# A macaron block on one core: the router written out, four one-hot buffers, indices read in place, and two unread products in each router step

## The chip, the cores and the metric

One Trainium2 chip; the kernel runs on one of its cores. The metric is the device time of one execution in microseconds, the median of three runs. Traces come from one profiled execution each.

## The reference

32 sequences of 256 tokens, 128 channels: 8192 tokens. A macaron block, in float32:

```python
x = x + 0.5 * ffn(layernorm(x))      # mixture of experts
x = x + attention(layernorm(x))      # 16 heads of 8, masked by chunks of 64
x = x + 0.5 * ffn(layernorm(x))      # the same weights again

def ffn(x):                          # 4 groups of 2 experts, 128 -> 256 -> 128
    macro = top1(sigmoid(x @ macro_w))                  # one of the 4 groups
    micro = sigmoid(einsum('td,gde->tge', x, micro_w))  # both experts of each group, normalized
    w = macro * micro                                   # (t, 8), of which 2 are not zero
    h = silu(x @ gate_w[e]) * (x @ up_w[e])
    return sum_e w[e] * (h @ down_w[e])
```

## The kernel before, in words

The tokens are 64 tiles of 128, and the whole of x stays in SBUF as `rows` (128 partitions x 64 tiles x a row of 132: 128 channels, then mean, variance or its root, and two weights). Each engine has a program of its own (`block.sync`, `block.gpsimd`, `block.scalar`, `block.vector`, `block.tensor`), written by hand with semaphores; no planner orders anything. SyncE (SP) only issues DMAs. Loops on an engine are either unrolled in Python or `Fori` loops on the chip; `wait` and `wait_apart` (L382 to L391) are the waits inside them. The stages, in this order on every engine:

*Router* (to 66 us). 16 steps `q` of four tiles. VectorE takes the statistics (L845, L849), subtracts the mean (L854) and copies mean and variance into the rows (L857). It waits for the chunks of x: one chunk is two steps, chunks 1 to 3 are waited for together and then 4 to 7 (L862 to L864). TensorE transposes the four tiles (L1193), ScalarE evacuates them (L653), TensorE multiplies by the router's 12 columns (L1199), ScalarE evacuates the logits (L656). GpSimd in the meantime makes constants (L495 to L514, masks L519 to L525) and fills the unused rows of the attention's stacks `q_stack`, `k_stack` and `v_aug` by memsets (L532 to L537). Then ScalarE rounds the two weights of the FFN to their high halves (L737, `gate_hi`, `up_hi`) and GpSimd subtracts to get the low halves (L542); VectorE computes 1/sqrt (`rsqrt`, L828) and scales the logits (L876).

*Sort* (`sort(r)`, r = 0 for the first FFN and 1 for the second). VectorE picks the group of each token and its two weights (L892 to L915), SP stores `rows` to DRAM as the table to gather from (`store_rows`), VectorE computes the token's place in an order by groups (L922 to L941). Then 16 one-hot steps of four tiles: VectorE compares `iota` with the slot number (272 columns, 68 per tile) and with the place in the slot (512 columns) (L950); ScalarE multiplies the slot one-hots by the partition number (L674), GpSimd by the tile number (L550); TensorE multiplies them (L1223) and accumulates the inverse permutation, from which VectorE makes `ids`, the tokens of each slot (L970 to L973). There are two buffers of one-hots.

*FFN* (`ffn(r)`). 68 slots of 128 tokens of one group. GpSimd gathers a slot's rows by an indirect DMA (L571), eight slots ahead, in a ring of 12, and scatters the result (L578); before each gather it copies the slot's column of `ids` into `slot_ids` (L569) and waits for the copy. VectorE normalizes (L984) and splits the transposed rows into high and low halves; TensorE computes gate and up (L1247 ff.), ScalarE silu (L694), VectorE the products (L1036), TensorE transposes (L1258) and multiplies down (L1293); VectorE adds the input (L1043), the last step of a slot. The first slots are written out on all engines, then comes a `Fori` loop over 12 slots, and the end is written out again.

*Attention* (402 to 912 us), then `sort(1)` and `ffn(1)`.

## Time and profile before

| | |
|---|---|
| median of 3 runs | 1214.04 us (1211.17 to 1217.37) |
| the profiled execution | 1210.27 us |
| its span in the trace | 1208.4 us |
| TensorE busy | 975.4 us, 81% of the span |
| VectorE | 860.5 us, 71% |
| ScalarE | 508.1 us, 42% |
| GpSimd | 503.0 us, 42% |
| chain that ended last | PE 25%, issue 25%, DVE 19%, POOL 18%, DMA 5%, ACT 3% |

The engines are PE (TensorE), PEld (its weight loads), DVE (VectorE), ACT (ScalarE), POOL (GpSimd) and SP. The span is the time from the first to the last recorded instruction; 1.9 us lie around it. A share of busy time is an average over four kinds of stages, each with another limit, so it says little on its own. The chain that ended last is followed back from the end, at each step to what released it; "issue" is time in which an engine waited for nothing that the profile shows. Buffers that share one piece of memory carry one name in the trace: `prob` is also the gate weights' raw copy, `slot_rows` and the one-hots, `norm_space` also `xn`, `xnT` and `slot_out`, `ffn_space` also the one-hots times numbers, `pv_s` also `onehot` and `place`.

### The profile page before, as it was taken

The numbers are of one execution on the slowest core, as the hardware profiler recorded it, in microseconds if no ns is written. First come the engines' busy times: TensorE is split into PE (matmuls) and PEld (weight loads), VectorE is DVE, ScalarE is ACT, GpSimd is POOL, SyncE is SP. The second block draws the span as 40 slices with busy tenths as digits, with TensorE's granted clock in tenths as the row PEclk, the third lists the DMA queues.
The fourth block names the chain that finished last, engine by engine and source line by source line (L and its number), as shares of the span: only waits on it lengthen the run. The fifth ranks groups of instructions, "written<-read, shape, count | busy, mean of one in ns | idle before, by whom it ended". The sixth has DMA issues, their size and how long they took to land.

```text
span 1208.4 us, 30053 instructions
## 1 busy us (share of the span) xinstructions
PE 975.4 (81%) x8156; PEld 722.0 (60%) x8221; DVE 860.5 (71%) x4056; ACT 508.1 (42%) x1137; POOL 503.0 (42%) x626
## 2 busy tenths in 40 slices
PE   2823899999864799989898999999882399989996
PEld 2811787767651466666666666666661178766774
DVE  7987666556545788888888889888857756545553
ACT  1223333333321366656565665666561233333332
POOL 8135666666643222212222222222000566666664
PEclk9999999999985799999999999999996589999999
DMA  8014111111118443433333333444302311111110
GB/s 254 0 49 97 39 38 38 40 37 39 36 48 216 111 109 102 106 102 91 101 96 100 90 99 93 106 107 107 81 3 65 84 39 38 36 34 39 37 39 21
DMA packets 77504, 89.67 MB, mean 74 GB/s; under 512 B 9276, under 2 KB 68292, under 8 KB 72416
## 3 DMA queue, kind: packets, MB, share of 16 engines
q1 hardware_dynamic: 68704, 71.46, 22.9%
q0 software_dynamic: 8704, 17.13, 5.3%
q8 instruction: 36, 0.59, 0.2%
q14 instruction: 60, 0.49, 0.1%
HBM read 58.88 MB, written 30.22 MB: 74 GB/s over the span
## 4 chain that ended last, share of the span: by engine, by line
PE 25%; issue 25%; DVE 19%; POOL 18%; DMA 5%; ACT 3%; POOLq 2%; SPq 1%; DVEq 1%; ACTq 0%
DVE bank L1070 6%; POOL prob L571 5%; POOL out L578 5%; POOL x L578 5%; DVE maxs L1070 3%; PE bank L1317 3%; PE bank L1385 3%; DMA q_stack<-negmaxT 3%; PE bank L1342 3%; POOL slot_ids L569 2%; PE bank L1361 2%; DVE prob L950 2%; PE bank L1368 2%; PE bank L1199 2%; PE bank L1347 1%
## 5 line engine op out<-in xcount | busy, mean ns | idle before, releaser
L1070 DVE CUSTOM_DVE_ANT_0 bank<-bank,mask_qk 128x256 f32<-128x256 f32 (+1 forms) x1024 | 331.2, 390 | 73.7 <-PE bank L1342 44.1
L763 ACT ACTIVATE prob<-bank 128x512 f32<-128x512 f32 x384 | 223.1, 601 | 80.1 <-PE bank L1361 61.7
L690 ACT COPY ffn_space<-bank 128x256 f32<-128x256 f32 x272 | 88.0, 376 | 289.9 <-PE bank L1258 289.9
L571 POOL DMA_INDIRECT prob<-token_rows,slot_ids x136 | 142.5, 1048 | 120.8 <-POOL slot_ids L569 70.1
L1036 DVE SCALAR_TENSOR_TENSOR ffn_space<-ffn_space,prob,bank 128x256 f32<-128x256 f32 x272 | 117.3, 473 | 55.3 <-ACT ffn_space L694 54.0
L1293 PE MATMUL bank<-down_s,ffn_space 128*128 x1088 | 152.3, 283 | 1.3 <-ACT ffn_space L690 1.3
L984 DVE TENSOR_SCALAR norm_space<-prob 128x128 f32<-128x128 f32 x136 | 48.8, 359 | 141.8 <-DMA prob<-token_rows,slot_ids 139.7
L1070 DVE DVE_READ_ACCUMULATOR2_ANT maxs<- 128x1 f32 x1024 | 143.3, 140 | 0.0
L1293 PEld LDWEIGHTS bank<-down_s,ffn_space 128*128 128x128 f32 x1088 | 131.9, 191 | 15.7 <-issue 7.4
L1342 PE MATMUL bank<-k_stack,q_stack 96*128 96x256 bf16 x512 | 96.4, 281 | 15.3 <-DMA k_stack<-qk_parts 9.5
L1258 PE MATMUL bank<-ident,ffn_space 128*128 128x128 f32 x544 | 86.1, 281 | 23.0 <-DVE ffn_space L1036 21.6
L1361 PE MATMUL bank<-q_stack,k_stack 98*128 98x256 bf16 x512 | 99.2, 275 | 0.0
L1258 PEld LDWEIGHTS bank<-ident,ffn_space 128*128 128x128 f32 x544 | 61.3, 141 | 61.1 <-issue 40.8
L694 ACT ACTIVATE ffn_space<-bank 128x512 f32<-128x512 f32 x136 | 83.7, 615 | 32.6 <-PE bank L1249 32.6
L612 POOL TENSOR_TENSOR rows<-rows,bo_s 128x512 f32 (+1 forms) x16 | 20.4, 1276 | 169.6 <-DVE norm_space L1057 169.6
L601 POOL CAST ffn_space<-ffn_space 128x512 bf16<-128x512 f32 x30 | 18.3, 610 | 171.1 <-ACT ffn_space L705 128.2
L1385 PE MATMUL bank<-prob,v_aug 128*32 128x256 f32 x1024 | 81.0, 388 | 0.0
L550 POOL TENSOR_TENSOR ffn_space<-prob,tile_no 128x272 bf16<-128x272 bf16 x32 | 26.3, 824 | 130.9 <-DVE prob L950 130.9
L578 POOL DMA_INDIRECT x<-norm_space,slot_ids x68 | 69.0, 1015 | 26.8 <-issue 19.2
L1357 PE MATMUL bank<-mask_kq,identb 128*128 128x256 bf16 x256 | 71.1, 278 | 11.2 <-DMA q_stack<-negmaxT 10.9
L578 POOL DMA_INDIRECT out<-norm_space,slot_ids x68 | 69.0, 1015 | 26.1 <-issue 19.5
L1247 PE MATMUL bank<-gate_hi,snT_hi 128*128 x136 | 66.4, 488 | 5.2 <-DVE snT_lo L996 2.7
(189 smaller groups left out, 2074.1 us busy)
## 6 DMA issues: line engine op xcount, KB each, us to landing
q_stack<-qk_parts SPq DMA_DIRECT2D x32, 576.0 KB
k_stack<-qk_parts SPq DMA_DIRECT2D x96, 192.0 KB
qk_parts<-ffn_space SPq DMA_DIRECT2D x64, 192.0 KB, 2.4
token_rows<-rows SPq DMA_DIRECT2D x16, 528.0 KB, 8.4
rows<-x SPq DMA_DIRECT2D x8, 520.0 KB, 7.2
rows<-in_x SPq DMA_DIRECT2D x8, 512.0 KB, 7.2
prob<-token_rows,slot_ids POOLq DMA_INDIRECT x136, 2.6
x<-norm_space,slot_ids POOLq DMA_INDIRECT x68, 2.4
```

What stands on the lines that cost most here:

```text
L571: g.indirect_dma_start(slot_rows[:, u, :], None, row_dram[r][:, :], bass.IndirectOffsetOnAxis(ap=slot_ids[:, u:u + 1], axis=0), bounds_che ...
L578: g.indirect_dma_start(FFN_DST[r][:, :], bass.IndirectOffsetOnAxis(ap=slot_ids[:, u:u + 1], axis=0), slot_out[:, u, 0:FFN_COLS[r]], None, ...
L690: s_.copy(hidT[:, 1 - w, cols], HT[1 - w][:, cols]).then_inc(f_hTs, 1)
L694: s_.activation(silu[:, w, :], GATE[w][:, :], ACT.Silu).then_inc(f_silu, 1)
L763: s_.activation(dst, src[:, :], ACT.Exp).then_inc(st_free, 1)
L1036: ins = v_.scalar_tensor_tensor(hid[:, w, h], silu[:, w, h], slot_rows[:, u, W0 + e:W0 + e + 1], UP[w][:, h], ALU.mult, ALU.mult)
L1070: ins = v_.tensor_tensor_reduce(src[:, j * keys:(j + 1) * keys], src[:, j * keys:(j + 1) * keys], mask_qk[:, 0:keys], 1.0, LEAST, ALU.add, ...
L1258: ins = t_.transpose(HT[1 - w][:, c * P:(c + 1) * P], hid[:, 1 - w, c * P:(c + 1) * P], ident[:, :])
L1293: ins = t_.matmul(Y[:, 0:C], hidT[:, 1 - w, c * P:(c + 1) * P], down_s[:, bass.ds(before + c * P, P)], start=(c == 0), stop=(c == FCH - 1))
L1342: ins = t_.matmul(dst[:, j * SEQ:(j + 1) * SEQ], q_stack[r][0:KMAX, u, h, 0:P], k_stack[r][0:KMAX, u, h, :], start=True, stop=True)
L1361: ins = t_.matmul(both[:, j, :], k_stack[r][0:KROWS, u, h, P:SEQ], q_stack[r][0:KROWS, u, h, :], start=False, stop=(j == 1), skip_group_ch ...
L1385: t_.matmul(dst[:, 0:SEQ], v_aug[:, 2 * u + 1, h, :], prob1[:, h % 8, :], start=(k == 0), stop=False, skip_group_check=True)
```

## The change

- Router: VectorE's program is written out and waits for one chunk of x at a time. The subtraction of the mean goes to ScalarE (tiles 0 to 2 of a step, with the sign turned, which ScalarE turns back when it evacuates the logits) and GpSimd (tile 3). `mv` has two buffers. The semaphore `r_xn` becomes two.
- TensorE: after the logits of each step, two products of `identb` with 512 columns of itself into bank 7, which nothing reads.
- GpSimd: constants are made between the router's steps. The stacks are filled by 12 DMAs on SP's queue (`fill_stacks`), behind the first `store_rows` and released by the last one-hot step; the ones in `v_aug` are set after the first FFN.
- Weights: `gate_hi` and `gate_lo` are made by VectorE ahead of the scaling of the logits, `up_hi` by ScalarE behind its router, `up_lo` by VectorE after `sort(0)`. `gate_lo` waits until both high halves are there.
- Sort: the one-hots have the tile as their innermost index, the numbers that they are compared with and multiplied by are bf16, and there are four buffers, in `k_stack[1]`.
- FFN: the indirect DMAs read their indices in `ids` itself; GpSimd's loop is written out; `slot_rows` is cleared ahead of the wait for the indices.

```diff
@@ router on GpSimd, ScalarE, VectorE, TensorE
+            def router():
+                def body(i, w):
+                    q = 2 * i + w
+                    wait_apart(pool, r_stats, 2 * q + 2)
+                    if not known(q) or q > 1:
+                        wait_apart(pool, r_xnT, q - 1)
+                    k = 3
+                    g.tensor_tensor(xn[:, w, k, :], mv[:, w, k, 0:1].to_broadcast([P, C]), tile(rows, 4 * q + k, 0, C),
+                                    ALU.subtract).then_inc(r_xn[1], 1)
...
+                def centre(q, w):
+                    act.wait_ge(r_stats, 2 * q + 2)
+                    wait(act, r_xnT, q - 1)
+                    for k in range(3):
+                        ins = s_.activation(xn[:, w, k, :], tile(rows, 4 * q + k, 0, C), ACT.Identity,
+                                            bias=mv[:, w, k, 0:1], scale=-1.0)
+                    ins.then_inc(r_xn[0], 1)
...
-                    wait(dve, r_xnT, q - 1)
-                    dve.wait_ge(r_stats, 3 * q + 2)
-                    for k in range(4):
-                        ins = v_.tensor_scalar(xn[:, w, k, :], tile(rows, 4 * q + k, 0, C), mv[:, k, 0:1], None,
-                                               ALU.subtract)
-                    ins.then_inc(r_xn, 1)
...
+                for i in range(NT // 8):
+                    dve.wait_ge(x_in[i], 16)
+                    for w in range(2):
+                        body(i, w)
...
                             ins = t_.matmul(LOG_BANK[1 - w][:, k * NLOG:(k + 1) * NLOG], xnT[:, 1 - w, k * P:(k + 1) * P],
                                             wr_s[:, :], start=True, stop=True)
                         ins.then_inc(r_log, 1)
+                        for k in range(2):
+                            t_.matmul(bank[7][:, :], identb[:, :], identb[:, :].unsqueeze(1).to_broadcast([P, 4, P]),
+                                      start=True, stop=True)
@@ weights
-            for k, (raw, hi, lo) in enumerate(((gate_raw, gate_hi, gate_lo), (up_raw, up_hi, up_lo))):
-                pool.wait_ge(weights_hi, k + 1)
-                g.tensor_tensor(lo[:, :], raw, hi[:, :].bitcast(F32), ALU.subtract).then_inc(weights_lo, 1)
...
+                rsqrt(rows[:, :, RSTD], rows[:, :, RSTD], NT)
+                dve.wait_ge(w_gate, 16)
+                v_.tensor_copy(gate_hi[:, :], gate_raw).then_inc(weights_hi, 1)
+                dve.wait_ge(weights_hi, 2)
+                v_.tensor_tensor(gate_lo[:, :], gate_raw, gate_hi[:, :].bitcast(F32), ALU.subtract).then_inc(weights_lo, 1)
                 scale_logits(r_log_s, NT // 4)
@@ fills
-                for stack, some, value in ((q_stack[r], slice(64, KMAX), 0.0), (k_stack[r], slice(64, KMAX), 0.0),
-                                           (k_stack[r], slice(KMAX, KROWS), TWO_BF16_ONES)):
-                    pairs = stack[some, :, :, :].rearrange("p u h t -> p (u h t)").bitcast(F32)
-                    step(g.memset(pairs, value))
...
+            def fill_stacks():
+                sp.wait_ge(inv_used, STEPS)
+                sp.wait_ge(fill_ready, 1)
+                zeros = v_aug[64:KMAX, :, :, :].rearrange("p k h c -> p (k h c)")
+                for r in range(2):
+                    for stack in (q_stack[r], k_stack[r]):
+                        for u in range(2):
+                            sp.dma_start(stack[64:KMAX, u, :, :].rearrange("p h t -> p (h t)").bitcast(F32),
+                                         zeros).then_inc(stacks_ready, 16)
...
@@ one-hots
-                        v_.tensor_tensor(hot_[:, INV * w:INV * (w + 1), :],
-                                               iota[:, 0:width].unsqueeze(1).to_broadcast([P, INV, width]),
-                                               where_[:, bass.ds(INV * step_, INV)].unsqueeze(2).to_broadcast(
-                                                   [P, INV, width]), ALU.is_equal).then_inc(ready, 1)
+                        v_.tensor_tensor(hot_[:, w, :, :], iota[:, 0:width, :],
+                                         where_[:, bass.ds(INV * step_, INV)].unsqueeze(1).to_broadcast(
+                                             [P, width, INV]), ALU.is_equal).then_inc(ready, 1)
...
-                    g.tensor_tensor(slot_num[:, mine, 1, :], slot_hot[:, mine, :],
-                                    tile_no[:, bass.ds(INV * step_, INV)].unsqueeze(2).to_broadcast([P, INV, SLOTS]),
+                    g.tensor_tensor(slot_num[:, w, 1, :, :], slot_hot[:, w, :, :],
+                                    tile_no[:, bass.ds(INV * step_, INV)].unsqueeze(1).to_broadcast([P, SLOTS, INV]),
                                     ALU.mult).then_inc(inv_tile, 1)
@@ FFN on GpSimd
-                        g.tensor_copy(slot_ids[:, u:u + 1], ids[:, bass.ds(s, 1)]).then_inc(id_step, 1)
-                        wait_apart(pool, id_step, r * SLOTS + s + 1)
                         g.indirect_dma_start(slot_rows[:, u, :], None, row_dram[r][:, :],
-                                             bass.IndirectOffsetOnAxis(ap=slot_ids[:, u:u + 1], axis=0),
+                                             bass.IndirectOffsetOnAxis(ap=ids[:, s:s + 1], axis=0),
                                              bounds_check=TOK - 1, oob_is_err=False).then_inc(f_load[u], 16)
...
-                pool.wait_ge(inv_ids, r + 1)
-                pool.wait_ge(weights_lo, 2)
-
-                step(g.memset(slot_rows[:, :, :], 0.0))
+                pool.wait_ge(weights_lo, 1)
+                step(g.memset(slot_rows[:, :, :], 0.0))
+                pool.wait_ge(inv_ids, r + 1)
                 pool.wait_ge(rows_out, 16 * 8 * (r + 1))
```

How the order on the engines changes, at three places. In each row stand the line, the operation and its sizes, and in brackets the semaphores that it waits for.

VectorE between the router and the sort, before (L838 is the last step of 1/sqrt, L876 the scaling of the logits, L892 the first step of the sort; `router_logits_sbuf` counts ScalarE's evacuations of logits):

```order
L838 SCALAR_TENSOR_TENSOR rows<-ln_t,ln_y 128x64 [waits ln_step]
L876 TENSOR_TENSOR logits<-logits,rows 128x768 [waits router_logits_sbuf,ln_step]
L892 TENSOR_REDUCE r_max<-logits 128x64 [waits const_done,ln_step]
L893 TENSOR_TENSOR prob<-logits,r_max 128x256 [waits route_step]
L895 TENSOR_TENSOR prob<-prob,group_no 128x256 [waits route_step]
```

And after the change:

```order
L890 SCALAR_TENSOR_TENSOR rows<-ln_t,ln_y 128x64 [waits ln_step]
L916 CAST gate_hi<-prob 128x2048 [waits gate_weights_in,ln_step]
L918 TENSOR_TENSOR gate_lo<-prob,gate_hi 128x2048 [waits weights_hi]
L928 TENSOR_TENSOR logits<-logits,rows 128x768 [waits router_logits_sbuf]
L944 TENSOR_REDUCE r_max<-logits 128x64 [waits const_done,ln_step]
L945 TENSOR_TENSOR prob<-logits,r_max 128x256 [waits route_step]
L947 TENSOR_TENSOR prob<-prob,group_no 128x256 [waits route_step]
```

1/sqrt is now followed by the two operations on the gate weights, and the second waits for `weights_hi`, which ScalarE also raises, with `up_hi`; the scaling of the logits stands behind it.

GpSimd at the start of the FFN and in its first slots, before (`slot_out_ready` is raised by VectorE when a slot's result is there):

```order
L586 MEMSET prob 128x1584 [waits weights_lo,inverse_ids]
L569 COPY slot_ids<-ids 128x1 [waits rows_out,const_step]
L571 DMA prob<-token_rows,slot_ids 128x132 [waits slot_ids_copied]
L569 COPY slot_ids<-ids 128x1
L571 DMA prob<-token_rows,slot_ids 128x132 [waits slot_ids_copied]
...
L578 DMA x<-norm_space,slot_ids 8192x130 [waits slot_out_ready]
L569 COPY slot_ids<-ids 128x1
L571 DMA prob<-token_rows,slot_ids 128x132 [waits slot_ids_copied]
```

And after the change:

```order
L624 MEMSET prob 128x1584 [waits weights_lo]
L611 DMA prob<-token_rows,ids 128x132 [waits rows_out,inverse_ids,const_step]
L611 DMA prob<-token_rows,ids 128x132 x7
L618 DMA x<-norm_space,ids 8192x130 [waits slot_out_ready]
L611 DMA prob<-token_rows,ids 128x132
...
L611 DMA prob<-token_rows,ids 128x132 [waits slot_scattered4]
L618 DMA x<-norm_space,ids 8192x130 [waits slot_out_ready]
```

The memset has lost its wait for the indices, and each gather and scatter stands by itself: the copies and the waits for them are gone.

TensorE in two of the router's steps, before (L1193 are the transposes, L1199 the products for the logits):

```order
L1193 MATMUL bank<-ident,norm_space 128x128 [waits router_xnT_sbuf,router_xn]
L1193 MATMUL bank<-ident,norm_space 128x128 x3
L1199 MATMUL bank<-wr_s,norm_space 128x12 [waits router_logits_sbuf,router_xnT_sbuf]
L1199 MATMUL bank<-wr_s,norm_space 128x12 x3
L1207 REGISTER_ALU
```

And after the change:

```order
L1248 MATMUL bank<-ident,norm_space 128x128 [waits router_xnT_sbuf,router_xn1,router_xn0]
L1248 MATMUL bank<-ident,norm_space 128x128 x3
L1254 MATMUL bank<-wr_s,norm_space 128x12 [waits router_logits_sbuf,router_xnT_sbuf]
L1254 MATMUL bank<-wr_s,norm_space 128x12 x3
L1258 MATMUL bank<-identb 128x512 x2
L1265 REGISTER_ALU
```

The transposes wait for two semaphores, one of ScalarE and one of GpSimd, and two products of 512 columns follow the logits of each step.

## Rows read from the trace of the kernel before

**Rows 1.** Timeline, router (start us, us, engine, line, operation, out<-in, count, [idle<-releaser]).
```profile
12.84 5.08 DVE L854 TENSOR_SCALAR norm_space<-rows,mv 128x128 f32 x4
14.23 7.14 POOL L532 MEMSET k_stack<- 32x4096 f32 x2
```

**Rows 2.** Timeline of TensorE, router, transposes of two successive steps.
```profile
39.59 1.09 PE L1193 MATMUL bank<-ident,norm_space 128*128 128x128 f32 x4
...
42.04 1.09 PE L1193 MATMUL bank<-ident,norm_space 128*128 128x128 f32 x4
```

**Rows 3.** Timeline of TensorE in the FFN: two products of 512 columns, then transposes.
```profile
125.62 0.63 PE L1247 MATMUL bank<-up_hi,snT_hi 128*128 x1
126.05 0.63 PE L1248 MATMUL bank<-up_lo,snT_hi 128*128 x1
...
245.53 0.65 PE L1258 MATMUL bank<-ident,ffn_space 128*128 128x128 f32 x4
```

**Rows 4.** Windows of the router (window, PE busy us, PE busy (count), PEclk, DMA, GB/s).
```profile
40.00:60.00 20.00, 20.00 (x100) 1.00 0.00 0
```

**Rows 5.** Timeline, end of the router and head of both sorts.
```profile
66.11 1.90 ACT L737 CAST gate_hi<-prob 128x2048 fp32r<-128x2048 f32 x1
66.32 0.96 DVE L876 TENSOR_TENSOR logits<-logits,rows 128x768 f32<-128x768 f32 x1 [3.66 <-ACT logits L656]
...
68.10 4.50 POOL L542 TENSOR_TENSOR gate_lo<-prob,gate_hi 128x2048 fp32r<-128x2048 f32 x1 [33.32 <-ACT gate_hi L737]
68.23 4.65 DVE L895 TENSOR_TENSOR prob<-prob,group_no 128x256 f32<-128x256 f32 x1
...
73.37 4.32 DVE L897 TENSOR_TENSOR pv_s<-group_no,r_min 128x256 f32<-128x256 f32 x1
...
920.50 0.42 DVE L895 TENSOR_TENSOR prob<-prob,group_no 128x256 f32<-128x256 f32 x1
```

**Rows 6.** Timeline of VectorE in the attention, the cast of 512 columns to bf16.
```profile
370.61 0.43 DVE L1138 CAST ffn_space<-ffn_space 128x512 bf16<-128x512 f32 x1 [2.52 <-ACT ffn_space L705]
```

**Rows 7.** Timeline, two one-hot steps.
```profile
109.79 0.68 DVE L950 TENSOR_TENSOR prob<-iota,pos_in 128x512 bf16<-128x512 bf16 x1
...
110.13 0.84 POOL L550 TENSOR_TENSOR ffn_space<-prob,tile_no 128x272 bf16<-128x272 bf16 x1 [0.56 <-DVE prob L950]
110.44 0.82 DVE L950 TENSOR_TENSOR prob<-iota,pos_slot 128x272 bf16<-128x272 bf16 x1
...
111.19 0.68 DVE L950 TENSOR_TENSOR prob<-iota,pos_in 128x512 bf16<-128x512 bf16 x1
```

**Rows 8.** Timeline, from the indices to the first gather.
```profile
114.49 1.42 POOL L586 MEMSET prob<- 128x1584 f32 x1 [2.13 <-DVE ids L973]
...
117.17 1.25 POOL L571 DMA_INDIRECT prob<-token_rows,slot_ids  x1 [1.01 <-issue]
```

**Rows 9.** Timeline of GpSimd in the FFN, one slot.
```profile
242.91 1.02 POOL L578 DMA_INDIRECT x<-norm_space,slot_ids  x1 [0.30 <-issue]
243.93 0.20 POOL L569 COPY slot_ids<-ids 128x1 int32 x1
244.98 1.05 POOL L571 DMA_INDIRECT prob<-token_rows,slot_ids  x1 [0.85 <-DVE norm_space L1007]
```

**Rows 10.** Timeline of VectorE in the first FFN, last step of a slot.
```profile
130.81 0.28 DVE L1043 TENSOR_TENSOR norm_space<-prob,bank 128x128 f32<-128x128 f32 x1
...
148.23 0.28 DVE L1043 TENSOR_TENSOR norm_space<-prob,bank 128x128 f32<-128x128 f32 x1
...
153.01 0.29 DVE L1043 TENSOR_TENSOR norm_space<-prob,bank 128x128 f32<-128x128 f32 x1 [0.88 <-PE bank L1293]
...
177.03 0.28 DVE L1043 TENSOR_TENSOR norm_space<-prob,bank 128x128 f32<-128x128 f32 x1
...
354.30 0.29 DVE L1043 TENSOR_TENSOR norm_space<-prob,bank 128x128 f32<-128x128 f32 x1 [1.59 <-PE bank L1293]
```

**Rows 11.** Page, part 6: DMA issues (KB each, median us from issue to landing).
```profile
token_rows<-rows SPq DMA_DIRECT2D x16, 528.0 KB, 8.4
```

233 lines of the change are left out of this document (135 added, 98 removed).

## The prediction

> **What bounds the kernel now.** The clock first. Four transposes of one tile group take 1.09 us on TensorE in the router [rows 2] and 0.65 in the FFN [rows 3]; the page's clock column prints full speed from the start, since no change is recorded before 127 us, so here the durations tell the level: the router runs at the lower one (1.2 GHz), the FFN at the upper (2.4 GHz). Then the stages, each by what its engines wait for.
>
> *Router, to 66 us.* Up to some 34 us VectorE's subtraction of the mean waits for GpSimd's large memsets: the four small operations that begin at 12.84 are drawn out over 5.08 us, until GpSimd's next memset is through [rows 1]. After that TensorE runs without a gap (20.00 of 20 us busy [rows 4]) at 2.45 us a step of four tiles (transposes 39.59 to 42.04 [rows 2]). So the first half is held by GpSimd's memsets, the second by TensorE at its lower level.
>
> *Sort's head.* ScalarE rounds both weights (1.90 each) when the logits are out, and GpSimd subtracts them for 4.5 us each; in that time VectorE's products of 256 columns take 4.65 and 4.32 us, where the same line takes 0.42 in the second sort [rows 5]. The two engines exclude each other.
>
> *One-hot steps.* A step of four tiles lasts 1.40 us (109.79 to 111.19): VectorE's 512-column compare 0.68, then GpSimd's product (it ends at 110.97, 0.50 after the compare), then the 272-column compare (ends at 111.26, 0.29 after the product), less 0.07 of overlap [rows 7]. It is the same exclusion again.
>
> *FFN.* GpSimd's chain per slot is scatter 1.02, copy of the indices 0.20, a wait of 0.85, gather 1.05, a wait of 0.30: 3.42 us [rows 9]. The last VectorE step of a slot falls 2.90 apart where GpSimd has slots in hand (130.81 to 148.23, six slots) and 3.00 in the loop (153.01 to 177.03, eight slots); at a loop's edge it is 4.78 (148.23 to 153.01); over the whole of the first FFN, 68 slots take 223.5 us from 130.81 to 354.30, so GpSimd's chain sets the pace of most of it [rows 10]. Attention (402 to 912 us) is not touched but for where its constants are made.
>
> **The router, part by part.** Three chunks of x no longer have to be in before step 2, and no such memset stands in VectorE's way: step 2's transposes start near 12.8 us, where VectorE only began its drawn-out subtraction for it [rows 1]. VectorE loses its subtraction, ScalarE gains three of the four tiles and GpSimd one; since TensorE was full at 2.45 us a step, VectorE with the subtraction was under that, and I take ScalarE, which had two evacuations a step, as under 3.2. GpSimd's constants now stand between steps; the largest of them is v_aug's memset, hidden by a step of 3.2 us, and if that cover were short it costs at most its excess once. So TensorE bounds all of it. It gets two products of 512 bf16 columns more. Their price: the nearest rows are products of 512 columns issued one behind the other, 0.63 us long at a spacing of 0.43 (125.62 to 126.05) at the lower level [rows 3]. Lower bound nothing (if they fell into gaps that the step before shows none of), upper bound 2 x 0.63; I take 2 x 0.43 less 0.1 for weight loads that they cover, since the engine is full and pipelined. A step is then 3.2 us (bounds 2.45 and 3.7). Step 15 starts at 12.8 + 13 x 3.2 = 54.4 us; its transposes, evacuation and the last logits bring ScalarE's last logits to about 59.5, where before it was at 66.1, when its rounding begins [rows 5]: 6.6 us sooner.
>
> **A new wait takes most of that.** VectorE now makes gate_lo, ahead of the scaling of the logits, and it waits until both high halves are there, the second of which ScalarE rounds only after its last logits. ScalarE's 1.90 [rows 5] brings it to 61.4. The subtraction of 2048 columns on VectorE: 256 columns take 0.42, 768 take 0.96 [rows 5], so 1.05 ns a column and 2.3 us in all. The logits are scaled at about 63.8 instead of 66.32 [rows 5]: **-2.5**. Behind the waiting gate_lo the whole sort is queued on VectorE; nothing else waits for it.
>
> **Sort's head.** GpSimd's two subtractions are gone, so 4.65 falls to 0.42 and 4.32 to about 0.6: **-8.0**. up_lo is made by VectorE after sort(0), 2.3 us, while the first gather is issued and lands and VectorE has nothing else: nothing.
>
> **One-hot steps.** The tile index is now innermost, both compares read and write packed runs of four bf16. The trace has no such compare. The bounds are the present 0.68 for 512 columns and 0.43, the cast to bf16 of 128 x 512 elements [rows 6], which is the nearest row at the doubled rate; I take 0.43, and 0.15 for the compare of 272 columns, because all three operands are now bf16 and packed. GpSimd's product I leave at 0.50. 0.43 + 0.50 + 0.15 - 0.07 = 1.0 us a step, 0.4 less, 16 steps: **-6.4** in each sort (bounds 0 and -6.4). Four buffers instead of two take away a wait for TensorE that is seldom the last one; nothing for it. The stores of the routed rows (issued from 84 us, 8.4 to land [rows 11]) move forward with the sort and stay hidden.
>
> **FFN's start.** Between the indices and the first gather lie today a memset of 1.42, the copy, and the wait: the gather stands at 117.17, 2.7 us after the indices [rows 8]. Now the memset is ahead of the wait and there is no copy; about 0.85 is left, as in the cycle [rows 9], with up to 0.7 of collision of the memset with VectorE, and the second gather comes 0.75 sooner: **-2.1**. In the first FFN the twelve fills (2.1 MB on SP's queue, released by the last one-hot) go out at just this time. From nothing to the 8.4 us that a 528 KB store takes to land among its like [rows 11] against 2.8 for a gather alone, so 0 to 5.6; I take 2.0, as the gather has its own queue and shares only the engines: **-0.1** there. The fill's other readers (the ones in v_aug, the attention) come 250 us later.
> The exclusion decides one more thing here, up_lo against the gather. By the Trainium skill (SBUF — State Buffer, "SBUF: two separate sides") the port pair of VectorE and GpSimd is locked for a whole instruction, and a DMA that GpSimd issues starves while it is locked; the trace agrees on the first half by the 4.65 of [rows 5]. By the second half the first gather would wait for up_lo's end, 2.3 us instead of 0.85, and the sum would be 1.5 higher.
>
> **FFN's pace.** Without copy and its wait GpSimd needs 1.02 + 0.30 + 1.05 + 0.30 = 2.67 us a slot, below what the compute chain takes. So the other engines set it: 18 intervals in written-out stretches at 2.91, 44 in loops at 3.00, five edges at 4.8, together 208.4 against 223.5: **-15.1**, and **-14.5** in the second FFN (222.9 before). The edges may shrink, as GpSimd's part of them is now written out: between 0 and 5 x 1.8 = 9 us less in each FFN. I keep them, since VectorE, ScalarE and TensorE still loop.
>
> **The sum.** -2.5 - 8.0 - 6.4 - 0.1 - 15.1 - 6.4 - 2.1 - 14.5 = -55.1. The profiled execution took 1210.27, so 1155.2 on its scale. The median of the runs stands 3.8 above it; I forecast **1159** for the median.
>
> **Rivals.**
> (a) *The products lift the clock in the router*, 0.17. At the upper level the 3.2 us would be 1.6 (transposes 0.65 for 1.09 [rows 2, 3]), and the other engines, each with work of nearly that length, make it about 1.9. 13 x (3.2 - 1.9) = -17, giving 1142. For it: they add 0.86 us of work of a dense kind to every step. Against it: TensorE was busy for 20.00 of 20 us in the router and stayed at the lower level [rows 2, 4], so being busy did not suffice. The Trainium skill (TensorE: Matmul & The Clock Gate, "Part 1: The HAM clock gate") has the slow level as the resting state, which sustained matmul activity releases; by that rule the result would be 1142, and its remark in Part 4 that a transpose does not count as busy in the same way would explain why [rows 4] shows none.
> (b) *The one-hots do not run at the doubled rate*, 0.11: the runs are only four long and one operand is broadcast. Both sorts keep 1.40 a step: +12.8, giving 1172. The type and packing speak against it; a broadcast inside speaks for it.
> (c) *The first FFN starts late*, 0.08: fills and up_lo together cost the upper bound, +3.6 and +1.5, with an edge or so: 1164.
> (d) *Slower than before: GpSimd pays for every short run*, 0.02. Its product of one-hots now walks 68 runs of four with the tile numbers repeated, and it stands in the chain of every one-hot step. The forecast leads by 55 us in 32 steps, 1.7 us a step, so it decides from an operation of 2.2 us, 25 ns a run over today's 0.50; at 60 ns a run a step is 5.1 us and the time 1290. Nothing shows such a price: the same operation today has four runs and 272 elements in 0.50.
> (e) *The change does not do what it says*, 0.02: the order shows the products on TensorE and no copy on GpSimd, so only something off the order is left, such as a wait in the FFN that takes the place of the copy's. Then the FFNs keep 223.5 and 222.9 and the time is 1159 + 29.6 = 1189.
>
> **How the numbers follow.** The forecast has 0.60. Its own bounds: router step 2.45 or 3.7 (-10 or +6), FFN edges (down to -18), one-hots (+12.8). The range 1139 to 1174 takes in (a), (b) and (c), and leaves out (d), (e) and the outer tails. A measurement of this kernel can tell 0.5%, 6 us, from no change. Faster by more: all but (d) and a trace of (e), 0.97; within: 0.01; slower: 0.02.
>
> **What would show it.** Right: transposes of 1.09 and a step of 3.2 us through the router; VectorE idle ahead of gate_lo with ScalarE's up_hi as its releaser, and the scaling of the logits near 64 us; 0.42 and 0.6 for the two products in sort(0); one-hot steps of 1.0; gathers and scatters of GpSimd that wait for slots instead of for themselves; 208 us for an FFN. Wrong: transposes of 0.65 before 55 us (a), a 512-column compare of 0.68 (b), a first gather that lands over 5 us after its issue (c), a GpSimd product over 2 us (d), FFN slots still 3.4 apart (e).

## The result

The changed kernel takes 1177.08 us (median of 4 runs, 1174.58 to 1181.62) where the kernel before took 1215.22 beside it: a ratio of 0.969, with a 95% interval of 0.965 to 0.974. That is 38 us faster. I had forecast 1159, a gain of 55, with a range of 1139 to 1174: the direction is right, the size is not, and the time lies outside the range. The profiled execution took 1175.71, 34.6 less than the 1210.27 of before.

### The profile page after: what moved, and what is told of

Its sections match the earlier page's. It is cut to its first block, busy times and chain, and to the rows that moved or that the text cites. A ratio compares the mean times of both kernels' runs of the same rounds, so it can differ in the third digit from the quotient of the medians.

```text
span 1174.0 us, 28943 instructions
## 1 busy us (share of the span) xinstructions
PE 978.5 (83%) x8188; PEld 735.5 (63%) x8253; DVE 820.1 (70%) x3995; ACT 522.4 (44%) x1184; POOL 449.8 (38%) x499
## 4 chain that ended last, share of the span: by engine, by line
PE 60%; DVE 19%; issue 9%; DMA 5%; ACT 3%; SPq 1%; DVEq 1%; ACTq 0%; POOL 0%; POOLq 0%
PE bank L1352 11%; DVE bank L1122 7%; PE bank L1306 6%; PE bank L1308 5%; PE bank L1307 5%; PE bank L1317 5%; PE bank L1444 3%; DVE maxs L1122 3%; PE bank L1376 3%; DMA q_stack<-negmaxT 3%; PE bank L1401 3%; PE bank L1420 2%; PE bank L1427 2%; PE bank L1254 2%; DVE k_stack L1003 2%
## 5 line engine op out<-in xcount | busy, mean ns | idle before, releaser
L611 POOL DMA_INDIRECT prob<-token_rows,ids x136 | 140.1, 1030 | 48.1 <-issue 44.3
L1122 DVE DVE_READ_ACCUMULATOR2_ANT maxs<- 128x1 f32 x1024 | 144.4, 141 | 17.7 <-issue 17.7
L1401 PE MATMUL bank<-k_stack,q_stack 96*128 96x256 bf16 x512 | 97.6, 284 | 35.8 <-DVE maxs L1122 23.9
L618 POOL DMA_INDIRECT x<-norm_space,ids x68 | 68.9, 1013 | 63.3 <-DVE norm_space L1059 39.2
L618 POOL DMA_INDIRECT out<-norm_space,ids x68 | 68.9, 1013 | 61.2 <-DVE norm_space L1095 30.7
L1317 PE MATMUL bank<-ident,ffn_space 128*128 128x128 f32 x544 | 82.7, 274 | 5.8 <-DVE ffn_space L1088 5.7
L1317 PEld LDWEIGHTS bank<-ident,ffn_space 128*128 128x128 f32 x544 | 64.8, 141 | 28.0 <-issue 12.4
L1401 PEld LDWEIGHTS bank<-k_stack,q_stack 96*128 96x128 bf16 x512 | 45.2, 100 | 55.8 <-DVE maxs L1122 36.3
L595 POOL TENSOR_TENSOR k_stack<-k_stack,tile_no 128x272 bf16<-128x272 bf16 x32 | 24.9, 797 | 135.7 <-DVE k_stack L1003 135.7
```

Source lines behind the costliest of these rows:

```text
L611: g.indirect_dma_start(slot_rows[:, u, :], None, row_dram[r][:, :], bass.IndirectOffsetOnAxis(ap=ids[:, s:s + 1], axis=0), bounds_check=TO ...
L618: g.indirect_dma_start(FFN_DST[r][:, :], bass.IndirectOffsetOnAxis(ap=ids[:, s:s + 1], axis=0), slot_out[:, u, 0:FFN_COLS[r]], None, bound ...
L1122: ins = v_.tensor_tensor_reduce(src[:, j * keys:(j + 1) * keys], src[:, j * keys:(j + 1) * keys], mask_qk[:, 0:keys], 1.0, LEAST, ALU.add, ...
L1317: ins = t_.transpose(HT[1 - w][:, c * P:(c + 1) * P], hid[:, 1 - w, c * P:(c + 1) * P], ident[:, :])
L1401: ins = t_.matmul(dst[:, j * SEQ:(j + 1) * SEQ], q_stack[r][0:KMAX, u, h, 0:P], k_stack[r][0:KMAX, u, h, :], start=True, stop=True)
```

## The profile after

First the place of the loss. The table divides both executions by the starts of VectorE's rows (scaling of the logits, first and last one-hot compare, first normalization, first and last addition of a slot) and of ScalarE's evacuations of the transposes in the attention (first to 16th); "forecast" is the prediction's term.

| stretch, us | before | after | change | forecast |
|---|---|---|---|---|
| start to scaling of the logits | 66.3 | 63.1 | -3.2 | -2.5 |
| to the first one-hot | 23.5 | 15.5 | -8.0 | -8.0 |
| one-hots of sort(0), first to last compare | 21.4 | 14.6 | -6.8 | -6.4 |
| to the end of the first slot | 19.6 | 20.1 | +0.5 | -0.1 |
| FFN(0), 67 intervals | 223.5 | 207.0 | -16.5 | -15.1 |
| to the attention's first transposes | 12.8 | 12.5 | -0.3 | 0 |
| **attention, first to 16th pair** | **454.3** | **480.2** | **+25.9** | **0** |
| to the second scaling | 97.3 | 96.3 | -1.0 | 0 |
| to the first one-hot | 15.5 | 15.9 | +0.4 | 0 |
| one-hots of sort(1) | 21.3 | 14.6 | -6.7 | -6.4 |
| to the end of the first slot | 20.1 | 17.4 | -2.8 | -2.1 |
| FFN(1) | 222.9 | 206.9 | -16.0 | -14.5 |

Every stretch that the change touches came out within 1.5 us of its term, together 5 us better than the sum. The stretch that it does not touch lost 26. Each column is one execution, and small differences in it mean little: in the twelve kernels here that have this code (the changed one and eleven of the experiments), the first slot of the first FFN takes 19.8 to 22.3 us and that of the second 17.4 to 19.2.

The router, in the timeline of TensorE: the transposes stand 3.22 us apart (31.27 to 34.49) at 1.06 us for four, the lower clock, about as [rows 2] had them (1.09); the two products take 1.01 with their overlap.

```profile
31.27 1.06 PE L1248 MATMUL bank<-ident,norm_space 128*128 128x128 f32 x4
...
33.69 1.01 PE L1258 MATMUL bank<-identb 128*128 128x512 bf16 x2
34.49 1.06 PE L1248 MATMUL bank<-ident,norm_space 128*128 128x128 f32 x4
```

The end of the router, in the timeline of all engines. VectorE waits 10.78 us ahead of gate_lo for ScalarE's up_hi, and the logits, complete at 59.05, are scaled at 63.08. The two operations of [rows 5] at 68.23 and 73.37 now take 0.42 and 0.59.

```profile
58.94 1.89 ACT L785 CAST up_hi<-ffn_space 128x2048 fp32r<-128x2048 f32 x1
...
60.87 2.29 DVE L918 TENSOR_TENSOR gate_lo<-prob,gate_hi 128x2048 fp32r<-128x2048 f32 x1 [10.78 <-ACT up_hi L785]
63.08 0.95 DVE L928 TENSOR_TENSOR logits<-logits,rows 128x768 f32<-128x768 f32 x1
...
64.97 0.42 DVE L947 TENSOR_TENSOR prob<-prob,group_no 128x256 f32<-128x256 f32 x1
...
65.89 0.59 DVE L949 TENSOR_TENSOR pv_s<-group_no,r_min 128x256 f32<-128x256 f32 x1
```

Two one-hot steps, in the same view: the 512-column compare of a first step takes 0.86 with GpSimd's product in its way, that of a second 0.41, and 1.98 us for two steps (83.10 to 85.08) instead of 2.80 [rows 7].

```profile
83.10 0.29 DVE L1003 TENSOR_TENSOR k_stack<-iota,pos_slot 128x272 bf16<-128x272 bf16 x1
83.11 1.56 POOL L595 TENSOR_TENSOR k_stack<-k_stack,tile_no 128x272 bf16<-128x272 bf16 x2 [0.42 <-DVE k_stack L1003]
83.31 0.86 DVE L1003 TENSOR_TENSOR k_stack<-iota,pos_in 128x512 bf16<-128x512 bf16 x1
...
85.08 0.28 DVE L1003 TENSOR_TENSOR k_stack<-iota,pos_slot 128x272 bf16<-128x272 bf16 x1
```

The start of the FFN, in the same view: the gather stands 1.0 us after the indices (97.16) instead of 2.7 [rows 8], but its issue takes 2.37 us beside VectorE's up_lo (97.08 to 99.36) instead of 1.25, and the first normalization comes 5.6 us after its begin instead of 2.8. Of these 2.8 us more, 1.1 are the longer issue and 1.6 the way from the issue's end to the normalization (100.49 to 103.67, 3.2 us instead of 1.6), in which the fills are under way; in the second FFN, which has neither, the issue takes 1.10 and the way 1.6.

```profile
98.12 2.37 POOL L611 DMA_INDIRECT prob<-token_rows,ids  x1 [2.15 <-issue]
...
103.67 0.35 DVE L1036 TENSOR_SCALAR norm_space<-prob 128x128 f32<-128x128 f32 x1 [4.31 <-DMA prob<-token_rows,ids]
```

The FFN, in the timeline of GpSimd: the copy is gone, and the next gather follows 0.31 after the scatter, 2.95 us a slot instead of the 3.42 of [rows 9]. The 0.60 to 0.64 ahead of a scatter are marked "issue", but the slots set them: in the first FFN nearly every scatter starts 1.7 to 2.0 us after VectorE's last step of its slot has ended, where in the kernel before it comes 4 to 8 us after it for most of them. GpSimd now waits for slots.

```profile
230.77 1.02 POOL L618 DMA_INDIRECT x<-norm_space,ids  x1 [0.64 <-issue]
232.09 1.02 POOL L611 DMA_INDIRECT prob<-token_rows,ids  x1 [0.31 <-issue]
233.72 1.02 POOL L618 DMA_INDIRECT x<-norm_space,ids  x1 [0.60 <-issue]
```

Now the attention. The waits of VectorE in it (us in total, times, longest) have one row that the kernel before does not have at all, of 17.7 us in four waits: "issue" is time for which the profile shows no event that is waited for. The same view of the kernel before stands under it; its three waits at the loop's branch are in both.

```profile
DVE maxs L1122 <- issue: 17.7, 4, 4.9
DVE bank L1122 <- issue: 9.4, 3, 3.2
```

```profile
DVE bank L1070 <- issue: 9.3, 3, 3.1
```

One of the four, in the timeline: VectorE stops between an instruction and the one that reads its accumulator, two parts of one maximum. TensorE, which waits for the maxima, stops with it for 5.0 us, and (windows: PE busy, granted clock) then works for some 5 us at the lower clock.

```profile
498.98 0.43 DVE L1122 CUSTOM_DVE_ANT_0 bank<-bank,mask_qk 128x256 f32<-128x256 f32 x1
...
503.97 0.08 DVE L1122 DVE_READ_ACCUMULATOR2_ANT maxs<- 128x1 f32 x1 [4.57 <-issue]
...
504.59 0.61 PE L1401 MATMUL bank<-k_stack,q_stack 96*128 96x256 bf16 x2 [5.02 <-DVE maxs L1122]
```

```profile
494.00:499.00 5.00, 4.23 (x59) 1.00 0.31 84
499.00:504.00 5.00, 0.57 (x5) 0.90 0.77 174
504.00:509.00 5.00, 4.19 (x23) 0.50 0.51 136
509.00:514.00 5.00, 5.00 (x46) 0.91 0.30 90
```

The other three are at 575.98 (4.27), 645.80 (3.99) and 715.89 (4.86): the same instruction in each of the four passes of VectorE's loop over the attention. The passes are 6.5 us longer than before on the mean (25.9 over four). Between two parts of one operation no semaphore stands, which makes the code itself the suspect. The granted clock falls behind all four stops (lower level from 503.0, 574.7, 646.4 and 714.7, for 23.9 us together), while it is full through the same stretch of the kernel before:

```profile
411.00:868.00 457.00, 416.90 (x4710) 1.00 0.39 101
```

## The experiments

Every kernel below is compared with the kernel before on its own chip; where a kernel has 54 more instructions, `pad54` is the one to hold it against, by the ratios, since the two may have run on different chips. "Attention" is the row of the table above. Without a second stop it takes 451.0 to 456.8 us in the kernels below.

### pad54 and bpad74: where the code lies

Waits that are already met are added ahead of VectorE's attention, two to an instruction. They change nothing but the number of instructions ahead of the loop.

```diff
+                for _ in range(108):
+                    dve.wait_ge(x_in[0], 16)
                 dve.wait_ge(x1_in[0], 16)
```

> The changed kernel with 54 more instructions on VectorE (waits that are already met) ahead of the attention, where VectorE waits 7 us for x. Its loop in the attention then begins at the same count of VectorE instructions as in the kernel before (1131 instead of 1077). Theory A, the place of the loop's code in VectorE's program decides whether loading it stops the engine a second time in each pass: the stops of 4 to 4.9 us between two instructions of one pair go, the attention is 14 to 18 us shorter, time near 1161. Rival B, the stop comes from the transfers that run at that moment, wherever the code stands: the stops stay, time 1177. Rival C, it is the new contents or places of buffers in the attention: 1177 too.

Measured: **1151.4** (1149.9 to 1153.8), ratio 0.953 (0.949 to 0.956). Attention 451.0 us instead of 480.2, 29 us less where 14 to 18 were expected, and VectorE's waits have no row for maxs any more, only the branch's:

```profile
DVE bank L1122 <- issue: 12.4, 4, 3.2
```

> The kernel before with 74 more VectorE instructions ahead of the attention, so that its loop begins at a count that differs from the changed kernel's 1077 by 128. Theory A with code loaded in pieces of 128 instructions: the second stop appears in the kernel before, some 15 us more, 1230. Theory A with pieces of 256: the loop lies in another way than in either kernel, and anything from 1215 to 1230 can come. Rivals B and C: 1215.

Measured: **1234.1** (1233.2 to 1234.6), ratio 1.020 (1.017 to 1.023), attention 478.0 us instead of 454.3. The stop of the changed kernel appears in the kernel before, in all four passes; one of them:

```profile
604.59 0.47 DVE L1070 CUSTOM_DVE_ANT_0 bank<-bank,mask_qk 128x256 f32<-128x256 f32 x1
609.22 0.08 DVE L1070 DVE_READ_ACCUMULATOR2_ANT maxs<- 128x1 f32 x1 [4.16 <-issue]
```

So 24 to 29 us of attention come and go with a number of instructions that do nothing. B and C fall: the transfers and buffers of `pad54` are those of the changed kernel, those of `bpad74` are those of before. The stops cost more than their 17.7 us. The granted clock, full in `pad54` where the changed kernel has its 23.9 us at the lower level, goes with the difference; no run separates the two.

The traces also hold the packets that carry code, so the suspect can be met directly. Part 3 of the changed kernel's page counts them (packets, MB, share):

```profile
q8 instruction: 36, 0.59, 0.2%
q14 instruction: 60, 0.48, 0.1%
```

By the DMA records of the traces, the packets of `q14` have 8192 bytes each, but for some small ones at the start, and those of `q8` 16384. In the changed kernel packets of `q14` end at 502.26, 574.32, 644.21 and 714.24, and VectorE goes on at 503.97, 575.98, 645.80 and 715.89, 1.59 to 1.71 us later. The stops at the branch end in the same way (packet 568.60, VectorE 570.22). In all 17 traces together VectorE has 74 waits of over 2 us for "issue" between 380 and 960 us, and every one ends 1.57 to 1.81 us after the end of such a packet. So a stop is a wait for code.

### pad110, pad182 and pad12: how it comes about

The same edit with 110, 182 and 12 instructions. In the built program (counting every instruction) the changed kernel's loop has 1077 of VectorE's instructions ahead of it and stops at its own 14th, the 1091st. Only the differences matter. An edge between two pieces stays where it is in the program, so 110 instructions more ahead of the loop bring it to the loop's 32nd instruction if pieces are 128 long (14 - 110 + 128), and to the 160th if they are 256 long.

> The changed kernel with 110 more VectorE instructions ahead of the attention. Theory A made exact: VectorE's code comes in pieces of 128 instructions; after the branch back, the piece behind the loop's first one is there only 5.8 us after the first instruction of the pass, wherever its edge lies. In the changed kernel the edge is at instruction 14 of the loop, reached after 1.4 us, so VectorE stops for 4.3; here it is at instruction 32, reached after 3.1 us: a stop of 2.6 us in each of four passes, between the two statistics' ends and the next maxima, attention 451 + 0.6 x 29 = 468, time near 1168. If only the loop as a whole has to lie right (rival A2), it is either 1151 or 1177.

Measured: 1168.7 (1164.6 to 1176.5), attention 469.5. The stop has moved to where the count with 128 says, between the loop's 31st and 33rd instruction (the 32nd is a wait, which no row shows), and has become shorter; the four last 2.99, 2.53, 3.36 and 2.28:

```profile
567.53 0.43 DVE L1122 CUSTOM_DVE_ANT_0 bank<-bank,mask_qk 128x256 f32<-128x256 f32 x1 [3.08 <-issue]
...
573.34 0.25 DVE L1168 BATCH_NORM_AGGREGATE mv<-stats 128x2 f32<-128x6 f32 x2 [2.53 <-issue]
```

> The changed kernel with 54 + 128 = 182 more VectorE instructions ahead of the attention. If VectorE's code comes in pieces of 128, the first edge is at instruction 88 of the loop, as with 54 more: no second stop, attention 451 to 455 us, time 1151 and a few us for the waits themselves (the gap before the attention has 7 us of room), up to 1156. If the pieces are 256, the edge is elsewhere and the attention takes 455 to 480.

Measured: 1161.3 (1159.2 to 1164.9), attention 456.8 and no second stop. That is what pieces of 128 ask for, but, other than the expectation has it, it does not tell them from pieces of 256: 14 - 182 + 256 is the loop's 88th instruction either way. What tells them apart is `pad110`, and `bpad74`, where the edge would be at the loop's 142nd instruction with 256, and the stop is at the 14th. The total is above the expectation because 182 instructions of waits take 11 us ahead of the attention (23.5 us from the last addition to the first transposes, instead of 12.4), more than the gap has room for.

> The changed kernel with 12 more VectorE instructions ahead of the attention, so that the edge is at instruction 2 of the loop, ahead of the first maxima. If the next piece arrives 5.8 us after the first instruction of a pass, whatever stands there, the stop becomes one with the 3.1 us at the branch and lasts 5.8 - 0 longer than without it (8 to 9 us in all), attention 451 + 5.8/4.4 x 29 = 489, time 1187. If the piece behind the branch is asked for together with the next where the edge is this near, only 3.1 us stand there: 1151.

Measured: 1177.9 (1173.4 to 1181.0), attention 481.0. The two stops have become one, of 9.37, 8.22, 8.21 and 9.18 us at the branch:

```profile
574.38 0.43 DVE L1122 CUSTOM_DVE_ANT_0 bank<-bank,mask_qk 128x256 f32<-128x256 f32 x1 [8.22 <-issue]
```

The stop is as long as expected (8 to 9), the attention is 8 us shorter than expected: a longer stop at the branch does not cost in proportion, and what one costs beyond its length I did not settle.

Across these kernels one rule holds: the next piece arrives 4.9 to 6.6 us after the first operation of a pass (575.98 - 570.22 = 5.8 in the changed kernel, 573.34 - 567.53 = 5.8 in `pad110`, at the least 4.9 in `bpad74`), and VectorE stops for what is left of that when it reaches the edge: at the 88th instruction nothing, at the 32nd some 2.8, at the 14th 4.4, at the 2nd all of it. By the Trainium skill (Runtime: NRT & Kernel Launch, "Instruction fetch mechanics") an engine's code is streamed in blocks and a taken branch to a block that is not held forces a fetch, an "ifetch stall"; the traces agree, with 3.1 us at branches back and the packets ahead of them. The same section of the Trainium skill has blocks of 256 instructions; here VectorE's edges lie 128 apart, by `bpad74` and `pad110`, and the measurement decides. What was not looked into is why the next piece takes its 5 to 6 us.

### no_products and products6: the two unread products

```diff
-                        for k in range(2):
+                        for k in range(6):
                             t_.matmul(bank[7][:, :], identb[:, :], identb[:, :].unsqueeze(1).to_broadcast([P, 4, P]),
```

> The changed kernel without the two unread products of each router step (the output is the same). If a router step is TensorE's work at the lower clock, it falls from 3.23 to about 2.45 us and the router is 10 us shorter: 1167. If without the products something else bounds a step, less is gained; if the products had raised the clock anywhere, the time would be 1177 or more. The attention keeps its stops under A, B and C.

Measured: 1168.4 (1164.0 to 1170.5); the logits are scaled at 51.8 instead of 63.1, 11.3 us sooner. The products cost what the prediction put on them, 0.78 us a step. The attention takes 484.7 here, with its stops, and so the total shows less of it: a ratio of 0.965 (0.961 to 0.968) against the change's 0.969 (0.965 to 0.974).

> The changed kernel with the 54 more VectorE instructions and six unread products in each router step instead of two (the output is the same). If TensorE stays at its lower clock: a step of 2.37 + 6 x 0.43 = 4.95 us, the router 14 x 1.72 = 24 us longer, 1175. If two were only too few to lift the clock (my rival a), transposes fall from 1.06 to 0.65 us and a step is about 2.6 to 3.0 us, 1142 to 1149.

Measured: **1145.6** (two runs, 1143.2 to 1148.1), ratio 0.947 (0.944 to 0.949) where `pad54` with two has 0.953: less, not more. The logits are scaled at 54.7 instead of 63.1. The first products run at the lower clock; then it rises and stays, with transposes of 0.60 and a step of 2.54 us in the timeline of TensorE:

```profile
11.10 2.72 PE L1260 MATMUL bank<-identb 128*128 128x512 bf16 x6
13.61 0.86 PE L1250 MATMUL bank<-ident,norm_space 128*128 128x128 f32 x4
...
15.12 1.46 PE L1260 MATMUL bank<-identb 128*128 128x512 bf16 x6
16.41 0.60 PE L1250 MATMUL bank<-ident,norm_space 128*128 128x128 f32 x4
```

The mechanism of rival (a) is real, and two products a step were too few to start it.

### gate_own and best: the wait for up_hi

```diff
-                v_.tensor_copy(gate_hi[:, :], gate_raw).then_inc(weights_hi, 1)
-                dve.wait_ge(weights_hi, 2)
+                v_.tensor_copy(gate_hi[:, :], gate_raw).then_inc(gate_rounded, 1)
+                dve.wait_ge(gate_rounded, 1)
...
             def up_low_half():
+                dve.wait_ge(weights_hi, 1)
```

> The changed kernel with a semaphore of its own for the rounded gate weights, so that gate_lo waits for VectorE's own cast alone and is done in VectorE's idle time of 10.8 us. The scaling of the logits then waits for the last logits at about 59 us instead of 63.1: 4.1 us less, 1173. If the sort's head were bound by something else (the constants, the weights' loading), nothing.

Measured: 1174.1 (1169.3 to 1180.4), the interval of its ratio (0.966 to 0.973) overlapping that of the change; the total alone does not settle 4 us, and in the profiled execution the first slot (22.3 for 20.1) and the attention (485.2 for 480.2) took more than that back. The timeline does: gate_lo is done in the idle time and the scaling waits for the last logits alone, at 59.16 instead of 63.08:

```profile
50.20 2.29 DVE L919 TENSOR_TENSOR gate_lo<-prob,gate_hi 128x2048 fp32r<-128x2048 f32 x1
59.16 0.96 DVE L930 TENSOR_TENSOR logits<-logits,rows 128x768 f32<-128x768 f32 x1 [6.67 <-ACT logits L706]
```

`best` joins this, the 54 instructions, and no products.

> The changed kernel with the 54 more VectorE instructions, without the two unread products, and with the semaphore of its own for gate_rounded. If the three are independent: 1151.4 - 11.3 - 4.1 = 1136. With the products gone the logits come earlier, so that gate_lo and ScalarE's up_hi are still off the path. Rivals: one of them covers another, 1140 to 1147.

Measured: **1133.1** (1131.8 to 1134.8), ratio 0.936 (0.935 to 0.937). The three together come within 3 us of the sum that takes them as independent.

### warm12, best_p4 and warm_only: starting the clock and holding it

These are `best` with products again: four in each step, or twelve in the first step that has logits and two (`warm12`) or none (`warm_only`) in the others.

```diff
-                        for k in range(2):
+                        for k in range(12 if known(q) and q == 1 else 2):
```

> The best kernel so far (54 more VectorE instructions, gate_lo behind its own semaphore) with four unread products in each router step (the output is the same). With six the clock rose and a step took 2.54 us, with two it stayed and a step took 3.23, with none 2.45. If four suffice to lift it: a step of 0.44 + 0.82 + 4 x 0.21 = 2.1 us, the router some 3 to 5 us shorter than without any, 1129. If not: 2.37 + 4 x 0.43 = 4.1 us a step, 1133 + 23 = 1156.

Measured: 1134.7 (1130.5 to 1140.5). Four lift the clock, a step takes 2.11, and the logits are scaled at 44.1 instead of 47.6; in the total, that is not to be told from `best`.

> The same, with twelve products in the first written-out router step that has logits, and two in each later step. Theory W, the level once reached is held by the two products of a step: transposes of 0.6 us to the end of the router, a step near 1.9 us (ScalarE's 1.8), the router 14 x 0.55 = 8 less and 12 x 0.43 = 5 more than without products, 1130. Rival, two are too few to hold it as well: the clock falls back within some steps, 3.23 us a step, 1133 + 11 + 5 = 1149.

Measured: **1130.7** (1127.0 to 1133.7), ratio 0.934 (0.930 to 0.938), the lowest median, though not clear of `best`. The step is 1.67 us to the end (19.55 to 21.22), the logits are scaled at 41.5.

```profile
11.13 5.22 PE L1262 MATMUL bank<-identb 128*128 128x512 bf16 x12
16.19 0.60 PE L1252 MATMUL bank<-ident,norm_space 128*128 128x128 f32 x4
...
19.55 0.60 PE L1252 MATMUL bank<-ident,norm_space 128*128 128x128 f32 x4
...
21.22 0.60 PE L1252 MATMUL bank<-ident,norm_space 128*128 128x128 f32 x4
```

> As warm12, with the twelve products in the first step and none in the later ones (the output is the same). If the router's own work holds the level: a step is bounded by ScalarE's 1.8 us or so, as in warm12 (1.68), router 41 us, 1130. If not, the clock falls back after the first steps and a step is 2.45 us again, router 47.6 + 5.2 = 53, 1138.

Measured: 1135.1 (1130.9 to 1137.8), the logits scaled at 48.1. Theory W holds: without products the granted clock falls within some steps, and this time the windows record it (PE busy, granted clock; `warm12` has 1.00 in all four):

```profile
12.00:20.00 8.00, 7.76 (x49) 1.00 1.14 346
20.00:22.00 2.00, 1.93 (x15) 0.83 1.01 422
22.00:24.00 2.00, 2.00 (x12) 0.50 0.99 414
24.00:40.00 16.00, 16.00 (x81) 0.50 0.12 32
```

### copy_back, hot_outer, hots2: the terms that held

> The changed kernel with the 54 more VectorE instructions and, on GpSimd, the copy of the indices and the wait for it in the FFN again, the loop still written out. If the copy is what made GpSimd the bound, its chain is 3.4 us a slot again, an FFN is near 223 us instead of 207 and the time near 1151 + 32 + 2 = 1185. If it was the loop's branches on GpSimd, an FFN stays at 207.

Measured: 1178.8 (two runs, 1178.7 to 1178.9), ratio 0.974 where `pad54` has 0.953, FFNs of 218.3 and 217.8. GpSimd's chain is the bound again, at 3.35 us (228.91 to 232.26), with most scatters 3 to 7.5 us after their slot's last step:

```profile
228.91 1.02 POOL L622 DMA_INDIRECT x<-norm_space,slot_ids  x1 [0.31 <-issue]
229.94 0.20 POOL L613 COPY slot_ids<-ids 128x1 int32<-128x1 int32 x1
230.91 1.05 POOL L615 DMA_INDIRECT prob<-token_rows,slot_ids  x1 [0.77 <-DVE norm_space L1063]
232.26 1.02 POOL L622 DMA_INDIRECT x<-norm_space,slot_ids  x1 [0.30 <-issue]
```

So the copy and its wait are worth 11 us of the 16 in an FFN, and not all 16, as was expected. The other 5 are argued, not shown: the loop on GpSimd is written out here too, and its wait after the copy is 0.77 us instead of the 0.85 of [rows 9], 0.08 in each slot.

`hot_outer` puts the tile index outermost again, in iota, the one-hots and the products (types and buffers as in the change).

> The changed kernel with the 54 more VectorE instructions and the one-hots in their old layout (the tile outermost, runs of 128 and 68; types and four buffers as in the change). If the innermost tile index is what halved VectorE's compares (0.68 and 0.44 to 0.41 and 0.29 us), a one-hot step is 1.4 us again instead of 0.98: 1151 + 2 x 6.6 = 1165. If it was the bf16 types and buffers: 1151.

Measured: 1162.1 (two runs, 1161.2 to 1163.1), ratio 0.960 (0.956 to 0.964); one-hots 21.3 us in both sorts, as before, with the 512-column compare at 0.68 again. The bf16 numbers and the four buffers gain nothing without the layout; whether the layout would gain without the bf16 numbers was not tried.

> The changed kernel with two buffers of one-hots instead of four, its attention's loop at the same count of VectorE instructions (1131). My step put the four buffers at nothing: 1151. If VectorE would wait for TensorE with two, a one-hot step is 1.2 to 1.4 us and the time 1158 to 1164.

Measured: 1158.3 (two runs, 1157.0 to 1159.6), ratio 0.957 (0.953 to 0.961), which overlaps that of `pad54`; one-hots 16.2 and 16.3 us instead of 14.6. The compare then waits for TensorE:

```profile
80.87 0.30 DVE L1003 TENSOR_TENSOR k_stack<-iota,pos_slot 128x272 bf16<-128x272 bf16 x1 [0.63 <-PE bank L1283]
...
82.98 0.30 DVE L1003 TENSOR_TENSOR k_stack<-iota,pos_slot 128x272 bf16<-128x272 bf16 x1 [0.42 <-PE bank L1283]
```

By the timeline, four buffers are worth 1.6 us a sort; what else is in the 7 us between the two medians I did not follow up (in the profiled execution the attention is 4 us longer than in `pad54` and the stretch from there to the second scaling 3 us).

## Why the prediction was wrong, point by point

- **The step that failed** is a half sentence: "Attention (402 to 912 us) is not touched but for where its constants are made". Its source is not touched, its place in VectorE's program is. In the built programs VectorE has 38 instructions more ahead of the first FFN's loop, where the router is written out, and 92 waits fewer between it and the attention's loop. So that loop moves from the 1131st to the 1077th instruction, its first edge from its own 88th instruction to its 14th, and that costs 26 us (`pad54`, `bpad74`). No term of the sum and no rival had a wait that is not in the source. With 54 instructions put back the ratio is 0.953, and the forecast's 1159 over 1214.04 is 0.955.
- **The lead that was there**: VectorE's waits for "issue" at the loop's branch, 3.1 us each, are in the trace of before. They are stops for code (each ends 1.6 to 1.8 us after a packet of `q14`); the prediction drew nothing from them, since they belong to a stage that it had set aside.
- **The router** came as worked out: 3.22 us a step for 3.2, scaling at 63.08 for 63.8, and `no_products` gives the price of the products, 11.3 us, with a step of 2.45 again.
- **The new wait** is there as described, and `gate_own` shows its price, 3.9.
- **Sort's head** -8.0 for -8.0. **One-hots** -6.8 and -6.7 for -6.4 each, a step at 0.99 for 1.0. Its parts were not those of the sum, so part of this is luck: the free 272-column compare takes 0.28 for 0.15, and GpSimd works on two steps in one go (1.56) while VectorE's compares stretch beside it to 0.86 and 0.73. That the buffers are worth nothing was wrong by 1.6 a sort (`hots2`), and with two buffers a gain of 5 would have been left.
- **The first FFN's start** +0.5 for -0.1. What stood beside up_lo was called free; the gather's issue took 1.1 us more beside it, and 1.25 again in `copy_back`, where it begins behind up_lo. That is less than the 1.5 that the prediction worked out by the rule of the Trainium skill (SBUF — State Buffer, "SBUF: two separate sides"), but the trace agrees with the rule: the issue ends at 100.49, 1.13 us after up_lo, which is what an issue alone takes (1.10 in the second FFN), as if it had been held until up_lo was through. The fills, put at 2.0, go with 1.6 us more from issue to normalization; no run is without them. The second FFN's first gather has neither in its way, and there the term was -2.8 for -2.1.
- **The FFN's pace** 207.0 for 208.4; GpSimd waits for slots, as said, though the copy and its wait give only 11 of the 16 us (`copy_back`). The gain was under-estimated by some 1.5 each, since the loop's stretches run at 2.97.
- **The rivals**: (a) did not come with two products, but its mechanism does with four or more; my argument against it, that a busy TensorE had stayed at the lower clock, holds for transposes and 12-column products and says little of dense ones. (b), (d) and (e) did not come, and of the 5.1 us of (c) some 2.7 did.

## What to carry to other kernels

A change of the number of instructions ahead of a long loop is a change of that loop: count where the code lies, look for waits on "issue" that stand between two instructions with no semaphore, and add or take away some instructions that do nothing before the rest is judged; here that moved either kernel by 2%. A stretch that a change "does not touch" belongs into the range of the forecast, unless its code stays where it was. And unread products are not free work for the clock: two in each step cost their own 0.78 us and changed nothing (`no_products`), while a burst of twelve that starts the clock with two a step that hold it brought the scaling of the logits to 41.5 us, against 47.6 with none at all; in the total that gain is not clear of noise.

## What the runs showed of the hardware

- After VectorE's branch back the first piece of code is there after 3.1 us of idle time and the next one 4.9 to 6.6 us after the first operation; pieces are 128 instructions (`bpad74`, `pad110`). VectorE goes on 1.57 to 1.81 us after the end of an 8192-byte packet of the instruction queue. A stop of 4.4 us cost 7.3 in all (480.2 against 451.0 in `pad54`, over four), and TensorE is at the lower clock behind it (0.50 in the window 504 to 509).
- TensorE was busy for 20.00 of 20 us with f32 transposes and narrow products [rows 4] and stayed at 1.2 GHz (1.09 us for four transposes); with four or six bf16 products of 512 columns in each router step it went to 2.4 GHz within two steps (0.60), with two in each step it did not (1.06). Once it was up, two in each step held it to the end of the router (`warm12`), and none let it fall (`warm_only`, 0.83 in the window 20 to 22 and 0.50 in the next).
- A bf16 compare of 512 columns takes 0.41 us with both inputs in packed runs of four (one of them repeated) and 0.68 with a repeated innermost element, in the same types (`hot_outer`).
